# Another order of TensorE's work in a software-pipelined stream of local attention and gated feed-forward layers

### What does this kernel compute?

```python
def attn_layer(x, Wqkv, qs, ksc, Wo):              # 16 heads of 64
    q, k, v = jnp.split(x @ Wqkv, 3, -1)           # Wqkv: 128 x 3072
    q = l2norm(q) * qs
    k = l2norm(k) * ksc
    q = q * cos * scale + rotate_half(q) * sin * scale
    k = k * cos * inv + rotate_half(k) * sin * inv
    out = local_attention(q, k, v)                 # windows of 32, softmax
    return out @ Wo                                # Wo: 1024 x 128
...
def ffn_layer(x, g, bln, W1, b1, W2, b2):
    xn = (x - mu) / jnp.sqrt(var + 1e-05) * g + bln
    a, gate = jnp.split(xn @ W1 + b1, 2, -1)       # 341 columns each
    return a * jax.nn.gelu(gate, approximate=False) @ W2 + b2
```

### Which lines change?

On TensorE a unit's order was: scores, transposes of q and k, value product, projection of v (odd units), projection of q and k, transposes of p, output product (every fourth unit), with pieces of the feed-forward in six places between. It becomes: scores, value product, transposes of q and k, transposes of p, then projection of q and k, output product and projection of v, with nearly all feed-forward products behind the transposes as well (`gate(2)` stands between the two groups of transposes, the variance ahead of the scores). The steps of the other engines are put in another order too, some a unit earlier or later, and the outer loop over layers is written out in Python. The core of the diff:

```diff
@@ stream
-            body(0, 0)
-            body(0, 1)
-            with eng.Fori(0, LAYERS - 1) as l:
+            for l in range(LAYERS):
+                body(l, 0)
+                body(l, 1)
                 with eng.Fori(2, QUADS) as q:
                     body(l, q)
-                body(l + 1, 0)
-                body(l + 1, 1)
-            with eng.Fori(2, QUADS) as q:
-                body(LAYERS - 1, q)
             body(LAYERS - 1, QUADS)
             body(LAYERS - 1, QUADS + 1)
@@ stream_tensor, emit: scores stay first; the value product moves up behind them
-                if at.ffn(14):
-                    v_gone()
...
+                if on(15):
+                    pe.wait_ge(L["pT"], n(15) + 1)
+                    pe.wait_ge(L["v"], at.pair(15) + 1)
...
+                    last.then_inc(L["PV"], 1)
                 if on(9):
                     pe.wait_ge(L["rot"], n(9) + 1)
...
-                if at.ffn(6):
-                    v_gone()
-                    pe.wait_ge(Fm["w1_split"], at.lf + 1)
-                    pe.wait_ge(Fm["xn"], at.F + 1)
-                    gate(0)
-                if at.ffn(10):
-                    v_gone()
-                    value(0)
-                if on(15):
...
+                if at.ffn(8):
...
+                    gate(2)
+                if on(13):
+                    pe.wait_ge(L["pn"], n(13) + 1)
+                    if at.again(13, 1):
+                        pe.wait_ge(L["pT"], n(13))
                     for h in range(G):
...
+                        last = nc.tensor.transpose(pT_ps[:, h * T:(h + 1) * T], p[:, (k - 13) % 4, h, :], ident[:, :])
+                    last.then_inc(L["T2"], 1)
                 if on(4):
@@ stream_scalar, emit: the copy of v goes behind the exponentials
-                if on(9) and k % 2 == 1:
-                    act.wait_ge(L["proj"], at.pair(9) + 1)
...
+                if on(9) and k % 2 == 1:
+                    act.wait_ge(L["proj"], at.pair(9) + 1)
+                    if at.again(9, 8):
+                        act.wait_ge(L["PV"], n(9) - 6)
+                    nc.scalar.activation(v_sb[:, (k - 9) % 8:(k - 9) % 8 + 2, :, :].rearrange("p u h n -> p (u h n)"), v_ps[:, :], ACT.Copy).then_inc(L["v"], 1)
@@ stream_vector, emit: a unit later
-                if on(11):
-                    dve.wait_ge(L["exp"], n(11) + 1)
+                if on(12):
+                    dve.wait_ge(L["exp"], n(12) + 1)
@@ stream_pool, emit: a unit later
+                if on(8):
+                    pool.wait_ge(L["rn"], at.pair(8) + 1)
+                    pool.wait_ge(L["rot0"], n(8) + 1)
...
-                if on(7):
-                    j4, jr = (k - 7) % 4, (k - 7) // 2 % 4
-                    pool.wait_ge(L["rn"], at.pair(7) + 1)
-                    pool.wait_ge(L["rot0"], n(7) + 1)
```

More of the change, by code:

```diff
@@ L984, in ffn, with ffn_before, values_at, two @@
                 return self.k in ks and (not self.fixed or 0 <= self.F < LAYERS * QUADS)
+            def ffn_before(self):
+                return not self.fixed or 1 <= self.F <= LAYERS * QUADS
+            def values_at(self, k):
+                return not self.fixed or self.U + k - 9 < LAYERS * UNITS
+            def two(self, d):
+                return self.l * (B // 2) + self.q * (QUAD // 2) + (self.k - d) // (2 * UB)
             def ffn_batch(self):
@@ L992, in renew @@
             def renew(self):
-                return self.layer_start(0) and not self.fixed
+                return self.layer_start(0) and self.l > 0
         def layer_loads(sp):
@@ L1057, in emit @@
                 on, n = at.on, at.n
[L1059 to L1067, removed]
                 def gate(c):
@@ L1075, in value @@
                     split_product(ffn_ps[0:m, :], [w[:, c0:c0 + m] for w in w1], [x[:, :] for x in xn]).then_inc(Fm["a"], 1)
+                if at.ffn(3):
+                    if at.values_at(1):
+                        pe.wait_ge(L["v"], at.P - 3)
+                    else:
+                        pe.wait_ge(Fm["xcg"], at.F + 1)
+                    pe.wait_ge(Fm["xsq"], at.F + 1)
+                    nc.tensor.matmul(ffn_ps[:, :], mean_w[:, :], xsq[:, :], start=True, stop=True).then_inc(Fm["var"], 1)
                 if on(10):
@@ L1085, in emit @@
                     last.then_inc(L["S"], 1)
-                if at.ffn(14):
-                    v_gone()
[L1088 to L1092, removed]
+                if on(15):
+                    pe.wait_ge(L["pT"], n(15) + 1)
+                    pe.wait_ge(L["v"], at.pair(15) + 1)
+                    if at.again(15, 1):
+                        pe.wait_ge(L["oT"], n(15))
+                    if on(16) and (k - 16) % 4 == 3:
+                        pe.wait_ge(L["res"], at.batch(16) + 1)
+                    for h in range(G):
+                        rows = slice(h % 2 * DL, h % 2 * DL + DL)
+                        last = nc.tensor.matmul(oT_ps[rows, h // 2 * T:(h // 2 + 1) * T], v_sb[:, (k - 15) % 8, h, :], pTl[:, (k - 15) % 2, h, :], start=True, stop=True)
+                    last.then_inc(L["PV"], 1)
                 if on(9):
@@ L1131, in emit @@
-                if at.ffn(12):
-                    v_gone()
-                    value(2)
+                if at.ffn(8):
+                    if at.values_at(7):
+                        pe.wait_ge(L["v"], at.P + 0)
+                    else:
+                        pe.wait_ge(Fm["gate"], 3 * at.F + 2)
+                    gate(2)
[3 more added lines that the diff above has]
+                        pe.wait_ge(L["pT"], n(13))
+                    for h in range(G):
+                        last = nc.tensor.transpose(pT_ps[:, h * T:(h + 1) * T], p[:, (k - 13) % 4, h, :], ident[:, :])
+                    last.then_inc(L["T2"], 1)
@@ L1143, in emit @@
                                   [w[:, 0:2, g * G * DL:(g + 1) * G * DL] for w in wqkv]).then_inc(L["proj_qk"], 1)
[L1144 to L1164, removed]
-                if at.ffn(10):
-                    pe.wait_ge(Fm["u"], 3 * at.F + 1)
-                    value(1)
+                if at.ffn(10):
+                    if at.values_at(9):
+                        pe.wait_ge(L["v"], at.P + 1)
+                    else:
+                        pe.wait_ge(Fm["gate"], 3 * at.F + 3)
+                    value(0)
+                if at.ffn(14):
+                    if at.values_at(13):
+                        pe.wait_ge(L["v"], at.P + 3)
+                    else:
+                        pe.wait_ge(Fm["u"], 3 * at.F + 3)
+                    pe.wait_ge(Fm["w2_in"], 32 * (at.lf + 1))
+                    pe.wait_ge(Fm["u"], 3 * at.F + 3)
+                    for c, (c0, m) in enumerate(FF_CHUNKS):
+                        last = nc.tensor.matmul(ffn_ps[:, :], w2[0:m, c, :], uf[0:m, c, :], start=(c == 0), stop=(c == 2))
+                    last.then_inc(Fm["y_mm"], 1)
                 if on(15) and (k - 15) % UB == UB - 1:
@@ L1175, in emit @@
                     last.then_inc(L["WO"], 1)
+                if at.ffn(6):
+                    if at.values_at(5):
+                        pe.wait_ge(L["v"], at.P - 1)
+                    else:
+                        pe.wait_ge(Fm["gate"], 3 * at.F + 1)
+                    gate(1)
+                if at.ffn(10):
+                    pe.wait_ge(Fm["u"], 3 * at.F + 1)
+                    value(1)
+                if on(9) and k % 2 == 1:
+                    if at.ffn(1):
+                        pe.wait_ge(Fm["xcg"], at.F + 1)
+                    elif at.ffn(3):
+                        pe.wait_ge(Fm["rstd"], at.F + 1)
+                    elif at.ffn(5):
+                        pe.wait_ge(Fm["gate"], 3 * at.F + 1)
+                    elif at.ffn(7):
+                        pe.wait_ge(Fm["gate"], 3 * at.F + 2)
+                    elif at.ffn(9):
+                        pe.wait_ge(Fm["gate"], 3 * at.F + 3)
+                    elif at.ffn(11):
+                        pe.wait_ge(Fm["u"], 3 * at.F + 2)
+                    elif at.ffn(13):
+                        pe.wait_ge(Fm["u"], 3 * at.F + 3)
+                    elif at.ffn(15):
+                        pe.wait_ge(L["z"], QUADS + at.F + 1)
+                    elif at.again(9, 2):
+                        pe.wait_ge(L["v"], at.pair(9))
+                    if at.renew() and k in (9, 11):
+                        pe.wait_ge(L["wqkv_split"], l * WEIGHT_GROUPS + UB + (k - 9) // 2 + 1)
+                    g = (k - 9) % UB
+                    split_product(v_ps[:, :], [x[:, (k - 9) // UB % 4, :] for x in xs], [w[:, 2, g * G * DL:(g + 2) * G * DL] for w in wqkv]).then_inc(L["proj"], 1)
@@ new lines, in emit @@
+                if at.ffn(0):
+                    if at.values_at(-1):
+                        pe.wait_ge(L["v"], at.P - 4)
+                    else:
+                        pe.wait_ge(L["z"], QUADS + at.F)
+                    pe.wait_ge(L["res"], at.F * QUAD + QUAD)
```

(99 more changed lines are left out.)

63 lines of the change are left out of this document (15 added, 48 removed).

### Where does the old version spend its time?

One profiled execution on the slowest core, in us unless ns is written; L12 is line 12 of the kernel. 1 busy time (PEld: TensorE's weight loads), 2 busy tenths in 40 slices (PEclk: granted clock), 3 DMA queues, 4 the chain that ended last, 5 costly groups with the idle time before them and its releaser, 6 DMA issues.

```text
span 4423.4 us, 109929 instructions
## 1 busy us (share of the span) xinstructions
PE 4139.7 (94%) x30384; PEld 3146.8 (71%) x30384; DVE 3504.4 (79%) x11903; ACT 3332.6 (75%) x11558; POOL 3073.5 (69%) x3387
## 2 busy tenths in 40 slices
PE   7888887999999999999999999999999999999997
PEld 5777775777767677767777677777677776777774
DVE  5666674888878888878888787888788887888884
ACT  1554553888878788878888787888788887888885
POOL 2333332987878787878787787878787877887773
PEclk9999997999999999999999999999999999999997
DMA  4222221000000000000000000000000000000000
GB/s 142 78 87 82 77 86 55 5 1 1 0 1 7 22 1 1 1 6 22 1 1 1 1 6 22 0 1 0 6 22 1 1 1 1 8 2 1 1 1 20
DMA packets 76145, 85.06 MB, mean 19 GB/s; under 512 B 13622, under 2 KB 69396, under 8 KB 74836
## 3 DMA queue, kind: packets, MB, share of 16 engines
q1 hardware_dynamic: 75732, 80.87, 5.7%
HBM read 45.33 MB, written 35.52 MB: 18 GB/s over the span
## 4 chain that ended last, share of the span: by engine, by line
PE 81%; ACT 6%; issue 5%; DVE 4%; POOL 3%; DMA 0%; DVEq 0%; SPq 0%; POOLq 0%; ACTq 0%; PEldq 0%
PE bank L453 11%; PE bank_pair L1084 10%; PE bank L1117 9%; PE bank L1098 9%; PE bank L1174 8%; PE bank L1155 7%; PE bank L455 7%; PE bank L454 7%; PE bank L1091 3%; ACT p L1231 1%; PE bank_pair L557 1%; PE bank L551 1%; PE bank L533 1%; PE bank L1164 1%; ACT p L634 1%
## 5 line engine op out<-in xcount | busy, mean ns | idle before, releaser
L1231 ACT ACTIVATE p<-p,mx 128x128 f32<-128x128 f32 x3072 | 1189.5, 392 | 93.2 <-DVE mx L1310 92.5
L1417 POOL TENSOR_TENSOR rot<-own_crossed 128x512 f32<-128x512 f32 x768 | 982.5, 1279 | 0.2 <-issue 0.2
L1391 POOL TENSOR_TENSOR rot<-rot,rn 128x512 f32<-128x512 f32 x768 | 804.5, 1048 | 134.2 <-ACT rn L1218 133.3
L1310 DVE CUSTOM_DVE_ANT_0 p<-bank_pair,band_f 128x128 f32<-128x128 f32 x3072 | 707.2, 285 | 143.6 <-PE bank L1155 81.0
L1386 POOL TENSOR_TENSOR p<-p,ri 128x512 f32<-128x512 f32 x768 | 801.4, 1044 | 20.7 <-issue 13.3
L1201 ACT ACTIVATE qkT<-bank 128x512 f32<-128x512 f32 x768 | 453.0, 590 | 395.5 <-PE bank L1098 391.4
L1084 PE MATMUL bank_pair<-qkT 64*128 64x128 f32 x6144 | 554.9, 299 | 40.5 <-DVE mx L1310 21.5
L1231 ACT ACTIVATION_READ_ACCUMULATOR p<-p,mx 128x1 f32 x3072 | 589.0, 192 | 0.0
L1329 DVE TENSOR_TENSOR own_crossed<-bank,rot_tab 128x512 f32<-128x512 f32 x768 | 527.3, 687 | 67.4 <-ACT sq L1260 62.8
L1361 DVE COPY pTl<-bank 128x512 f32<-128x512 f32 x768 | 513.4, 668 | 83.9 <-PE bank L1155 79.5
L453 PE MATMUL bank<-wqkv_hi,xs_lo 128*128 128x512 f32 x1152 | 534.5, 464 | 44.8 <-ACT xcg L1237 22.6
(11 more groups left out here) (198 smaller groups left out, 7405.2 us busy)
## 6 DMA issues: line engine op xcount, KB each, us to landing
pos_scratch<-pos_sb SPq DMA_DIRECT2D x32, 1020.0 KB, 4.4
sc<-pos_scratch SPq DMA_DIRECT2D x32, 512.0 KB, 4.0
wqkv_raw<-in_L_ffn_Wqkv SPq DMA_DIRECT2D x6, 1536.0 KB, 7.6
ctx_sb<-in_ctx SPq DMA_DIRECT2D x32, 128.0 KB, 3.5
wo<-in_L_ffn_Wo SPq DMA_DIRECT2D x6, 512.0 KB, 4.2
mrow<-in_mask_BxS_fk SPq DMA_DIRECT2D x1, 2048.0 KB, 7.7
x_all<-in_x SPq DMA_DIRECT2D x4, 512.0 KB, 8.8
out<-res SPq DMA_DIRECT2D x8, 256.0 KB, 2.3
```

The lines of the kernel that those rows point to most:

```text
L1231: last = nc.scalar.activation(p[:, j, h, :], p[:, j, h, :], ACT.Exp, bias=mx[:, j, h:h + 1], scale=-1.0, accum_out=psums[:, j, h:h + 1])
L1310: last = nc.vector.tensor_tensor_reduce(p[:, (k - 10) % 4, h, :], s_ps[:, h % 2, h // 2 * T:(h // 2 + 1) * T], band_f[:, :], -1.0, -3 * MA ...
L1391: nc.gpsimd.tensor_tensor(rot[:, j4, :, :], rot[:, j4, :, :], rn[:, jr, (k - 7) % 2, :].unsqueeze(2).to_broadcast([128, 2 * G, DL]), ALU.m ...
L1417: nc.gpsimd.tensor_tensor(rot[:, j4, :, :], own[:, j4, :, :], crossed[:, j4, :, :], ALU.add).then_inc(L["rot0"], 1)
```

### How fast was the old version?

| | before |
|---|---|
| median of 3 runs | 4423.99 us (4423.98 to 4425.69) |
| profiled execution | 4425.53 us, span 4423.4 us |
| PE busy | 4139.7 us, 94% |
| PE weight loads busy | 3146.8 us, 71% |
| DVE busy | 3504.4 us, 79% |
| ACT busy | 3332.6 us, 75% |
| POOL busy | 3073.5 us, 69% |
| chain that ended last | PE 81%, ACT 6%, issue 5%, DVE 4%, POOL 3% |

### Did it help?

Change in run time: -2.7%.

The changed kernel took 4302.02 us (4299.27 to 4308.4, 4 runs) against 4424.36 us for the kernel before on the same chip: a ratio of 0.9725, with an interval of 0.9708 to 0.9742, 122 us less. The profiled execution's span is 4297.2 us against 4423.4 us.

The account below looks back on a forecast made before the run. TensorE was taken to bound the kernel, with gains only between its groups. Saving 0.15 us in each of 768 units gives 115 us, with outer turns counted as nothing: 4310 us, range 4235 to 4430 us.

Parts of the forecast that it names:

- TensorE sets the time: In a stretch inside the stream TensorE is busy 236.03 of 240 us; the chain is one TensorE group after another.
- its seams: Between TensorE's groups: before, each unit pays about 0.15 us ahead of the transposes and 0.20 us ahead of the products.
- Saved 0.15 us a unit, 115 us.: On TensorE, the reordered groups save 0.15 us in each of 768 units, 115 us in all.
- The cut: The 0.20 us ahead of products may return, as one product behind p's transposes took 0.45 us; 0.15 us counted.
- The other two prices: On TensorE, transposes behind the scores take 0.59 us; the four transposes of p behind a long product take 0.44 us.
- the way to the other side: Scores wait for a transposes' copy, ScalarE's copies ahead: 0.1 us a unit adds 77 us, near 4500 us; slower: chance 0.18.
- Writing out the layers removes five outer turns, counted as nothing.: At the outer loop over layers, five outer turns go by writing it out; gain counted as nothing.

### Why was the prediction right in its time, and where its terms were off?

**The main cause.** The prediction said that TensorE sets the time and that the change pays by its seams, the steps from one group of matmuls to the next. The largest single part of the gain is the one that was forecast: the 512-column products no longer stand behind the value product. The first matmul of a product took 0.43 us there and takes 0.23 us behind the transposes, 0.20 us in each of 768 units. With the value product alone put back ahead of the products, the changed kernel took 4467.11 us instead of 4302.02 us, 165 us more. That is also 43 us more than the kernel before (4424 us): all the rest of the change, without this, is a loss. So the measured 122 us are 165 us from the seam less 43 us that the rest costs on balance. The saving shows in the time only together with the other engines' new orders, as told below.

**"Saved 0.15 us a unit, 115 us."** The prediction took 0.20 us from the trace of the kernel before and cut it to 0.15 us, since one product behind the transposes of p had taken 0.45 us. The cut was wrong. That product's weight load started just after VectorE had ended a feed-forward result that it needed, and in the changed kernel the products behind these transposes take 0.23 us. The other two prices held to the hundredth: 0.59 us for the first transposes, also behind the value product, and 0.44 us for the second. The term is 154 us by count and 165 us by the run.

**"TensorE sets the time, so what it saves is saved."** This was the weak step. In the straight-line bodies (0 and 1 of a layer; 2 to 7 are turns of a loop) the saving did not show at all: body 1 took 71.9 us before and 71.7 us after. TensorE is busy for 2.4 us less with the same work, and 2.2 us of new waits stand there, for ScalarE's copy of the attention output ahead of the output product (0.9 us), for the feed-forward's 1/std (0.8 us) and its normalized input (0.5 us). The first matmul behind each pause takes longer too, so the three cost 2.95 us of the 3.2 us that 16 units save. The prediction named waits for ScalarE as the way to the other side, priced at 77 us; they came, together with the feed-forward's new places, and cost more than that. With the value product put back and all else as changed, the straight-line body took 75.4 us where the kernel before took 71.9 us, 3.5 us or, over 48 bodies, 168 us. With only the attention groups of TensorE in the new order, and the other engines as before, the kernel took 4443.57 us, 20 us more than the kernel before: GpSimd's scaling of p came too late (98 us of waits), and two feed-forward products stood too close for VectorE to empty the buffer between them.

**"Writing out the layers removes five outer turns, counted as nothing."** Wrong by 22 us. Only four back edges went (a back edge is the jump from the end of a loop turn to the start of the next). Each held TensorE for 3.8 to 5.65 us, and at the first the granted clock was 0.50, 1.2 GHz, in the 3 us behind it. Body 2 behind such an edge took 77.1 to 79.2 us, and 71.8 us after. With the outer loop alone put back, the changed kernel took 4323.78 us, 22 us more; with the layers alone written out, the kernel before took 4371.99 us, 51 us less. About half of those 51 us came with a jump of VectorE's that fell from 2.8 to 0.3 us in five of six layers.

**What the prediction did not see.** Two stalls that the new orders take away. At the inner back edge VectorE's jump takes 2.8 us or more before and after. Before, VectorE's last work of a body waited for TensorE's last transposes, nothing was queued behind it, and VectorE was idle for 2.74 us; after, it has more work queued and is idle for 1.35 us. The 30 bodies behind such edges fell by 43.8 us in all, about what two waits of TensorE there had taken (43 us). TensorE's new order was enough for that: with its attention groups alone moved, a loop turn cost 0.3 us over a straight-line body, not 1.4 us. At the start of a layer GpSimd waited for ScalarE ahead of its weight splits (13.4 us over five splits at the first such start), with work for TensorE queued behind them; the five bodies there fell from 433.7 to 383.2 us in all. With GpSimd's split alone moved the kernel before took 4394.95 us, 28 us less.

**Where luck came in.** These gains and the new waits nearly cancel. So the measured time, 4302.02 us, lies within 8 us of the forecast 4310 us, though the term it was made of was too small by 40 to 50 us, and what is gained at edges and layer starts and what the new waits cost were both left out of it. The direction and the main cause were foreseen; that the time came so near is luck. By place, the 122 us lie at back edges and layer starts; by cause, taking the seam back costs more than all of them.

Not settled: how the new waits of 2.2 us a body divide between TensorE's own order and the later units of the feed-forward's steps, as no run moved the feed-forward's steps alone; and how much of the inner back edge is hidden by VectorE's queued work, and how much by TensorE's new waits.

### What carries over to other kernels?

Look at what each group of matmuls pays for its neighbour: here one group moved by a few lines was worth 165 us (4467 against 4302 us), with no matmul more or less. But try such an order together with the orders of the engines that feed it; TensorE's order alone made the kernel slower (4443.57 against 4424 us). Do not count a pause by its idle time alone: the first matmul behind it took about 0.25 us more than in an unbroken row. Read loops at their back edges, where an engine with nothing left to do when its branch is read pays almost the whole jump (2.74 us of 2.8 here), and one with queued work pays less (1.35 us); and keep work that waits for another engine at the end of a unit, not at its head.

### What was not expected of the hardware?

- The same loop body of VectorE, with the same instructions, paid 2.8 us or more for its jump in one program and 0.3 us in another, where only the outer loop was written out; ScalarE's jump took 0.25 us in some layers and 2.4 to 2.7 us in others of the changed kernel. By the Trainium skill, page "Runtime: NRT & Kernel Launch", section "Instruction fetch mechanics", it matters whether the target lies in the window of pages that the engine holds. The traces agree: at the inner back edges each long jump of VectorE has a packet of instructions about 1.0 to 1.3 us behind its branch, and its short jumps with the layers written out have none at that place. That the place of the code decides which it is was not tested by moving the code.
- In the kernel before, the outer back edge cost TensorE's sequencer (the part that reads its instructions) 5.9 to 7.6 us from its branch to the next instruction, and left the array idle for 3.8 to 5.65 us.
- A 512-column product's first matmul took 0.20 us longer behind the value product, whose stationary tile is 128 x 64, than behind 128 x 128 transposes. In the timeline its weight load starts 0.17 us after the last load there, and directly behind the last load in the other case. Why the tile of 64 columns should do this was not tested; the Trainium skill, page "TensorE: Matmul & The Clock Gate", section "Architectural detail: the array is 16× 32×32, not 1× 128×128", says that TensorE can pull weight loads ahead of matmuls in flight, which the second case shows and the first does not.
